# GRU stage of a four-layer graph network: the last target tile (24) takes its sums from gathered edge rows

### What does this kernel compute?

```python
def _L1_gnn_ref(h, relvectors, w_ih, w_hh, b_ih, b_hh, edge_src, edge_dst, edge_rel):
    msg = h[edge_src] + relvectors[edge_rel]
    red = jax.ops.segment_sum(msg, edge_dst, num_segments=h.shape[0])
    return _gru_cell(red, h, w_ih, w_hh, b_ih, b_hh)
...
h = jnp.maximum(_layernorm(x, axis=-1), 0.0)
x = x + _L1_gnn_ref(h, L1_gnn_relvectors, L1_gnn_w_ih, L1_gnn_w_hh, L1_gnn_b_ih, L1_gnn_b_hh, src, dst, edge_type_16)
# edges: dst = (3125 * uniform ** 2), sorted, so the later tiles of nodes have fewer edges
```

### What was edited?

Tile 24 is taken into the list of far visits of the GRU stage, with its 9 gathers, and is summed by `far_gru` in place of the dense passes. For p = 12 `far_gru(12, 0)` is called in turn 11 of TensorE's loop, as for every far pair; ScalarE's reload of the stored columns, which goes with the last far turn, moves from turn 11 to turn 12.

```diff
-    for stage, order, tiles in ((0, MEAN_ORDER, range(MEAN_FAR, TILES)), (1, GRU_ORDER, range(FAR, TILES - 1))):
+    for stage, order, tiles in ((0, MEAN_ORDER, range(MEAN_FAR, TILES)), (1, GRU_ORDER, range(FAR, TILES))):
...
-    FAR_TURNS = [p for p, g in enumerate(GRU_GROUPS) if FAR <= 2 * g < TILES - 1]
+    FAR_TURNS = [p for p, g in enumerate(GRU_GROUPS) if FAR <= 2 * g]
...
-            far = FAR <= tiles[0] < TILES - 1
+            far = FAR <= tiles[0]
...
             if p in FAR_TURNS:
-                far_gru(p, 1)
+                if len(group_tiles(p)) > 1:
+                    far_gru(p, 1)
...
             if far and p in FAR_TURNS:
-                act.wait_ge(F["used"], VISITS[VISIT[1, 2 * GRU_GROUPS[p] + 1]].stop)
+                act.wait_ge(F["used"], VISITS[VISIT[1, group_tiles(GRU_GROUPS[p])[-1]]].stop)
```

More of the change, by code:

```diff
@@ L1142, in tensor @@
             if p in FAR_TURNS:
-                far_gru(p, 1)
+                if len(group_tiles(GRU_GROUPS[p])) > 1:
+                    far_gru(p, 1)
             else:
```

### What did one profiled run look like?

One profiled execution on the slowest core, in us unless ns is written; L12 is line 12 of the kernel. 1 busy time (PEld: TensorE's weight loads), 2 busy tenths in 40 slices (PEclk: granted clock), 3 DMA queues, 4 the chain that ended last, 5 costly groups with the idle time before them and its releaser, 6 DMA issues.

```text
span 1243.9 us, 23475 instructions
## 1 busy us (share of the span) xinstructions
PE 1146.6 (92%) x9320; PEld 899.3 (72%) x9320; DVE 710.9 (57%) x2025; ACT 442.2 (36%) x948; POOL 366.2 (29%) x547
## 2 busy tenths in 40 slices
PE   1699999998999999799999999999999998999990
PEld 1466666777999897466788888767676677889970
DVE  7976456775666767352154545244465565654566
ACT  3756554428666661111112122122222221212123
POOL 7820000112000001666011111655675311365210
PEclk9999999999999999899999999999999999999995
DMA  4210000004132221433245453333343221122103
GB/s 165 84 35 1 1 1 1 2 1 154 63 96 84 84 84 53 144 90 89 95 146 176 167 166 110 98 103 94 115 128 98 79 94 52 44 59 59 31 10 105
DMA packets 63827, 101.35 MB, mean 81 GB/s; under 512 B 11004, under 2 KB 42359, under 8 KB 63714
## 3 DMA queue, kind: packets, MB, share of 16 engines
q1 hardware_dynamic: 44420, 59.73, 14.7%
q0 software_dynamic: 12032, 27.45, 7.6%
q10 hardware_dynamic: 7262, 12.63, 3.1%
HBM read 64.66 MB, written 35.09 MB: 80 GB/s over the span
## 4 chain that ended last, share of the span: by engine, by line
PE 83%; DVE 7%; POOL 3%; issue 2%; ACT 2%; DMA 2%; DVEq 0%; ACTq 0%
PE ps L542 35%; PE ps L2176 11%; PE ps L941 8%; PE ps L2200 4%; PE ps L907 3%; PE ps L1041 3%; PE ps L1043 3%; PE ps L896 3%; PE ps L969 2%; PE ps L1067 2%; PE ps L1047 2%; PE ps L1045 2%; POOL pairA L1883 2%; PE ps L954 1%; PE ps L1091 1%
## 5 line engine op out<-in xcount | busy, mean ns | idle before, releaser
L542 PE MATMUL ps<-big,pairB 125*128 125x250 fp8e4 (+1 forms) x2600 | 304.1, 267 | 0.6 <-DVE big L1417 0.6
L542 PEld LDWEIGHTS ps<-big,pairB 125*128 125x128 f16 x2600 | 239.6, 98 | 30.4 <-issue 2.8
L2176 PE MATMUL ps<-pairA,adj 125*125 125x512 f16 x625 | 205.8, 402 | 0.0
L826 POOL TENSOR_TENSOR st<-st,mhalf 125x1 f32<-125x1 f32 x100 | 62.9, 629 | 336.3 <-DVE st L1543 335.1
L542 PE MATMUL ps<-adj,pairB 125*128 125x250 fp8e4 (+1 forms) x1300 | 146.3, 267 | 1.2 <-DVE pairB L1605 1.2
L542 PEld LDWEIGHTS ps<-adj,pairB 125*128 125x128 f16 x1300 | 123.3, 99 | 15.6 <-DVE pairB L1605 1.5
L2113 ACT ACTIVATE adj<-ps 125x450 fp8e4<-125x450 f32 (+6 forms) x191 | 97.4, 518 | 99.8 <-PE ps L2202 98.7
L2202 PEld LDWEIGHTS ps<-wih 128*128 128x128 bf16 x615 | 84.4, 144 | 51.3 <-issue 0.2
L2202 PE MATMUL ps<-wih 128*128 128x7 bf16 (+5 forms) x615 | 101.5, 178 | 0.0
L941 PE MATMUL ps<-pairA,adj 125*125 125x512 f16 x450 | 100.5, 384 | 0.3 <-issue 0.2
L941 PEld LDWEIGHTS ps<-pairA,adj 125*125 125x125 fp8e4 x450 | 62.3, 139 | 37.7 <-issue 3.2
(11 more groups left out here) (340 smaller groups left out, 1934.8 us busy)
## 6 DMA issues: line engine op xcount, KB each, us to landing
t_adjTp<-big SPq DMA_DIRECT2D x25, 400.0 KB, 2.6
big<-t_adjTp ACTq DMA_DIRECT2D x25, 400.0 KB
t_pairs<-pairA SPq DMA_DIRECT2D x50, 112.0 KB
t_xh<-work SPq DMA_DIRECT2D x13, 256.0 KB
pairB<-in_x SPq DMA_DIRECT2D x5, 640.0 KB, 9.7
t_h0p<-pairB SPq DMA_DIRECT2D x5, 640.0 KB, 2.9
work<-t_xh SPq DMA_DIRECT2D x25, 128.0 KB
xin<-t_xh SPq DMA_DIRECT2D x25, 128.0 KB
```

The costliest lines, as they stand in the source:

```text
L542: last = pe.matmul(out, src[:, j, FEAT * part + 128 * c:FEAT * part + 128 * (c + 1)], rhs(j, p), start=(n + part == 0 and not begun), stop ...
L826: g.tensor_tensor(st[:, 9:10], st[:, 8:9], k.mhalf[:, 0:1], ALU.pow).then_inc(S[rstd], 1)
L2176: last = pe.matmul(k.ps[0:P, 6 + t % 2, :], k.adj[:, j, PITCH * i:PITCH * i + P], k.pairA[:, j, :], start=(j == 0), stop=(j == TILES - 1))
```

### What were the times without the change?

| | before |
|---|---|
| median of 3 runs | 1251.86 us |
| the profiled execution | 1249.13 us, span 1243.9 us |
| TensorE busy (PE) | 92% of the span, 83% of the chain that ended last |
| VectorE (DVE), ScalarE (ACT), GpSimd (POOL) busy | 57%, 36%, 29% |
| from 984.3 to 1017.0 us: PE, DVE, ACT, POOL busy | 32.7, 23.1, 9.8, 4.2 us of 32.7 |
| granted TensorE clock in that stretch | 1.00 of full |
| gathers (L850) between 740 and 1010 us | 104, about 0.97 us each on GpSimd |
| GpSimd idle for gathered rows to land, ahead of the gathers into `big`, same stretch | 2.1 us |

### Faster or slower?

Slower: a run takes 1.2% more time than it did.

The changed kernel took 1267.54 us (median of 10 runs, 1262.37 to 1270.97) against 1252.23 us (10 runs, 1249.26 to 1256.64): a ratio of 1.0117, 95% interval 1.0094 to 1.0140.

What follows compares the result with a forecast made beforehand. TensorE stands about 10.5 us for late gathers, so VectorE, which sets the pace, begins cell 20 12.2 us later, less its 2.08 us gap: about 10 us. The sum is 1251.9 + 10 = 1262 us, range 1257 to 1267.

Steps and rivals of the forecast that it cites:

- Dense sums cost 5.7 us, gathered ones 2 us, and TensorE isn't the limit there: Tile 24, GRU stage: two dense half passes of 2.86 us become 36 matmuls of 1.98; TensorE already waits 1.20 for VectorE.
- One gather goes out at once, five between the deviations: GpSimd's queue, last GRU cells: one added gather at once, five between deviations 17 and 18, three after; delay some 0.5 us.
- The rows are there 13.7 us after the sums of tile 23 begin: Tile 24's gathers: last three run from 990.2 to 993.9 us, some 2.1 us to land, there at about 996.
- VectorE begins cell 20 12.2 us late, and wins 2.08 us back: VectorE, cells 20 to 22: starts cell 20 12.2 us later, then sets the pace, closing its 2.08 us gap before cell 22.
- The step that failed: TensorE, sums of tile 24: 36 matmuls should cost 1.98 us, as for tile 23; no lower clock counted.
- could add: TensorE after the stall: a lower clock could add to the forecast 1262 us; no size given.
- about 10: End of GRU stage: the last cell and first full GCN pass move by about 10 us, 12.2 less the 2.08 gap.
- The late reload of the columns stays hidden: Reload of the stored columns, moved later by the change: should stay hidden; no time added for it.

### Why was the prediction right in direction and mechanism, and 5 us short in size?

In this part "local" time counts from the first matmul of the sums of tile 23, and the first full GCN pass is the first run of matmuls that needs the last GRU cell.

The main cause, outright: the change puts the sums of tile 24 ahead of GRU cells 20 and 21 in TensorE's queue, where their nine gathers have not landed, and TensorE stands 11.30 us with the cells ready behind it. With the same gathered sums moved behind the two cells the kernel took 1251.71 us, as before (1251.38); with dense sums for tile 24, nine gathers that nothing reads, and a wait for them in that place it took 1265.04 us (the last of them landed 2.2 us later after its issue there than in the changed kernel, and that kernel has no gathered sums, so the size is alike and not the same); with the same unread gathers and the wait two cells later it took 1249.20 us.

Slower by 10 us was forecast, 1262 us in a range of 1257 to 1267. Measured were 1267.54 us, half a microsecond past the upper end, and 15.3 us above the kernel before of the same series (1252.23 us).

- *Dense sums cost 5.7 us, gathered ones 2 us, and TensorE isn't the limit there.* Right. With the gathered sums behind cells 20 and 21, where TensorE waited only 0.83 us for them, nothing was gained: the first full GCN pass began 1.52 us earlier, and took 7.84 us instead of 6.20, at a lower granted clock (0.71 and 0.83 in its two halves).
- *One gather goes out at once, five between the deviations (GpSimd's small layer norm operations) of cells 17 and 18, three after that of cell 18, which they delay by 0.5 us.* Right, gather for gather; the delay was 0.70 us. It cost nothing: with dense sums and the nine gathers unread and out of the way the first full GCN pass began at the same local time to 0.01 us.
- *The rows are there 13.7 us after the sums of tile 23 begin (996 us), 2.1 us after the last issue.* Nearly right: 14.20 us. The term that was short is the landing: from the end of the last gather's issue (1002.38 us) to TensorE's start (1005.22 us) it was 2.8 us. The Trainium skill (DMA: Bandwidth & Descriptors, section "Anatomy of one DMA — SWDGE (gpsimd) path") gives a fixed cost of about 2.0 us for a transfer, most of it in completion, and adds the time of the bytes to it. The trace has more here, and the measurement stands.
- *VectorE begins cell 20 12.2 us late, and wins 2.08 us back, as it then sets the pace.* The second half was right, to 0.1 us. The first was 14.55 us: of the 2.35 us more, 1.5 belong to the step that failed, and 0.55 to the rows that landed later.
- *The step that failed is the clock: the term for the 36 matmuls of tile 24 was taken as 1.98 us, and the first full GCN pass was given no term at all; a lower clock stood only as something that "could add".* The sums took 3.60 us and the GCN pass 9.03 us instead of 6.20. The granted clock was 0.57 and 0.55 in the stretches behind the two stalls (11.30 and 4.38 us of idle TensorE), 1.00 before and after. With filler matmuls in both stalls it stayed at 1.00, the two took 1.98 us (3.44 without fillers, both from the first matmul to cell 20) and 6.20 us, and the delay of the first product behind the GCN pass fell from 15.24 to 10.79 us, the "about 10" of the forecast. The 3.44 − 1.98 + 9.03 − 6.20 = 4.3 us between are clock. The Trainium skill (TensorE: Matmul & The Clock Gate, section "Wait — 56ns, not 53.3ns?") has matmuls start N / 1.2 GHz apart when cold, and N / 2.4 GHz + 2.5 ns when warm; an estimate from it for 125 columns is 104 and 55 ns. The trace agrees: the 1.98 us are 55 ns for each of 36, and the 3.44 us are 96 ns, at a granted clock of 0.57, so with a few of them at the full level.
- *The late reload of the columns stays hidden.* Right as far as is known: in the changed kernel it was issued 7.6 us ahead of the GCN stage (1027.32 us), the first full GCN pass waited for VectorE's `pairB` and no wait for the columns stands in the trace. The kernel that took 1251.71 us has it behind the sums of tile 24 too, but earlier (22.4 us local against 36.3).

Why the nine gathers are late was read from the trace and the code, and not tried. The first goes out early, the second stands behind cell 17's deviation, and the last seven fill buffers of tile 23, so they can't begin before its sums do. Seven issues of 1.25 us and 2.8 us to land are 11.6 us behind that point even without deviations between them, an estimate from these rows, and 14.20 us were measured. Issuing them in another order alone would then win at most 2.6 of the 11.3 us; the place of the sums is what counts. Other buffers for them were not tried.

Left open is how much of the 15.3 us the times would give to the clock. The 4.3 us are from one trace of each kernel. By its median the kernel with the fillers lost 9.2 us and not 15.3, by its ratio (1.0099 against 1.0117) only 2.3 us less than the change, and the intervals of the two ratios overlap.

### What carries over to other kernels?

Before work is moved from data at hand to data that is fetched, lay out in one line when its last transfer can land: buffer release, issue slots, queue neighbours, landing. Then put it in the in-order queue behind whatever is ready at that time; here two cells further back was the difference of 15 us. And when a stall of many microseconds on TensorE is forecast, add to it a term for the half clock of the work that follows, at each stall that the first one causes downstream: here 1.5 us behind the stall of 11.30 us and 2.8 us behind that of 4.38 us.

### What was not expected of the hardware?

- A lower clock was seen behind a short wait too, in one trace of each kernel. A TensorE wait of 1.20 us ahead of the first full GCN pass left the granted clock at 1.00, and the pass took 6.20 us. A wait of 2.57 us at the same place, with the gathered sums behind cells 20 and 21, went with 0.71 and 0.83 in the two halves of the pass, and 7.84 us. A wait of 4.38 us, in the changed kernel, went with 0.55 at first, and 9.03 us. So taking 3.7 us of work off TensorE ahead of a wait bought nothing.
- The low level can come late. In the pass behind the wait of 2.57 us the clock was 1.00 in the first microsecond, 0.50 from 2 to 4 us after its start, and 1.00 again from 5 us on, with TensorE busy throughout.
- The longer stall didn't cost more clock: 1.5 us behind 11.30 us of idle TensorE, 2.8 us behind 4.38 us.
- Filler matmuls cost nothing in a stall: 46 of them took 10.14 us of the wait, and the sums of tile 24 still began 14.06 us behind those of tile 23 (14.20 without them).
